# Graph network layer on one core: bucket counts in bf16, places filled in part by part, and layer norm for two node groups at a time

## The chip, the cores and the metric

One core of one Trainium2 chip. The metric is the device time of one execution in microseconds (us), the median of the runs shown.

## The reference

6,250 nodes carry 256 features, and 100,000 edges (src, dst, distance) are sorted by dst, not by src. With silu(v) = v·sigmoid(v):

```python
h = maximum(layernorm(x), 0)
rbf = exp(-0.5 * ((d[:, None] - centers) / (abs(widths) + 1e-5)) ** 2)
r = silu((rbf * env(d)[:, None]) @ rbf_w1 + rbf_b1) @ rbf_w2 + rbf_b2   # env: cosine, 0 from d = 10 on
W = silu(silu(r @ filt_w1 + filt_b1) @ filt_w2 + filt_b2) @ filt_w3 + filt_b3
agg = segment_sum((h[dst] @ node_w + node_b) * W, src)                  # 6250 rows
out = layernorm(h + agg) * ln_g + ln_b
result = x + out * sigmoid(out @ gate_w + gate_b)
```

## The kernel before

The text speaks of four stages. The engines' programs are written by hand and run in order; every dependency is a semaphore.

**Node stage.** Ten groups of five node tiles (640 rows). SP loads x into three slots (L457), each load behind h_ready of the group three before. VectorE takes the statistics, the root by Newton steps on 128x5 tiles (L1088 to L1119) and shift (L1129); ScalarE makes h (L708); TensorE transposes (L815) and multiplies by node_w (L830, the bias by L828); ScalarE writes the rows to hn_tab (L724). Between groups VectorE counts, for each of 49 buckets (128 nodes each), the edges of part 0 by source (`count`, L1002), splits three biases in bf16 parts (`biases`, L1141; TensorE waits for it before group 1, L856), prepares the edges' envelope (`phase`, `envelope`), and at g = 6 makes table 0 with TensorE (`tables`, L1005 and L833): where each bucket's rows begin in by_node. GpSimd then zeroes the last tile of 32 buckets and SP that of 17 (L617, L483); SP issues distances 2 and 3 behind its share (L535).

**Edge loop.** 49 iterations of 4 chunks (512 edges) on all engines at once. `step` on TensorE: z2 of chunks t and t-1 (L899), weights_of(0) of t-2 (L916, L919), z3 of t-1 (L938), weights_of(1). ScalarE applies Silu twice to each result. VectorE, in this order: product of t-3 (L1254), two remainders `rest2` (L1230), product of t-2, rest1 (odd k) or two `basis` (k = 2), then what was put between (below), then two `rest3` (L1237), for which the next weights_of(0) waits. GpSimd gathers h rows (L622) and scatters messages to by_node (L636): 32 indirect DMAs per iteration, a scatter behind the superchunk's targets (L1262, L1259), a gather behind the products of two superchunks before. VectorE's L1249 waits for a scatter.

A message goes to its place among the rows of its source's bucket. Until iteration 14 (part 0) VectorE works the places out per superchunk at odd k (`targets`, L1189 to L1204). For parts 1 to 3 (iterations 14 to 26, 27 to 37, 38 to 48; 208, 176 and 176 columns of the edge grid) it counts their 147 buckets in chunks 8 to 19 (L1295), makes their tables at the start of iteration 5 (L1041), and in iterations 5 to 11 fills all places, two buckets a step (L1298): one comparison over 560 columns, three scans, one predicated copy (`places_of`, L1056). What is put between stands here in the step:

```python
                sum_of(2)
                if k % 2 == 1 and a < FIRST[1]:
                    targets(n * 2 + k // 2, n, k // 2)
                if BULK[0] <= a < BULK[1]:
                    for i in range(2 * k, min(2 * k + 2, 7)):
                        places_of(b, b * 5)
                sum_of(3)
```

**Sums.** by_node is read back in quads (4 tiles), ring of three (L486), once SP has seen the scatters of a part land (`landed`). From iteration PH_IT = 16 on each iteration takes six quads: VectorE makes a pick matrix (L1210), TensorE multiplies (L878), VectorE adds to agg (L1219). 198 of 270 quads are summed so. SP zeroes unused tiles in iterations 2 to 5 (L521) and bucket ends in 6 to 26 (L530); src_c (L433), from which targets start at L1193, goes through the same queue.

**Last stage.** The other 72 quads, then layer norm, gate and output of ten groups (L1350).

## Time and profile before

| | us |
|---|---|
| median of 3 runs (2706.32 to 2711.46) | 2707.11 |
| the profiled execution, its own time | 2707.66 |
| its span, first to last instruction | 2705.9 |
| TensorE, VectorE, ScalarE, GpSimd busy | 2249.6, 1900.1, 1406.9, 1702.6 |

The span is read by stages. Here an iteration begins where ScalarE starts L749 of its first chunk: iteration 0 at 127.7 us, 1 at 165.6, 5 at 359.8, 16 at 921.8, 17 at 981.7, 27 at 1418.4, 36 at 1812.7, 48 at 2339.2. A window between two such times is an iteration or a run of them.

### The profile page before, as it was taken

The page shows a single profiled execution, that of the slowest core. Times are in us where ns is not written, and L with a number is a line of the kernel's source. Part 1 is how long each engine was busy: PE and PEld are TensorE (multiplying, and loading weights), DVE is VectorE, ACT ScalarE, POOL GpSimd, SP SyncE. Part 2 cuts the span into 40 slices and gives each one's busy share as a digit, 9 for nine tenths or more (in the row PEclk, how much of TensorE's full clock was granted, in tenths as well). Part 3 has the DMA queues.
Part 4 walks back from the last instruction along what each step waited for, and adds up shares of the span by engine and source line. Part 5 has one row for each costly group of instructions (what it writes and reads, how often), then busy time and mean ns, then how long its engine had stood idle before and what let it go on. Part 6 is the DMA issues. An engine that isn't in the chain of part 4 may idle for free. (4 is left out here: it accounts for less than half of the span.)

```text
span 2705.9 us, 53269 instructions
## 1 busy us (share of the span) xinstructions
PE 2249.6 (83%) x12110; PEld 1765.4 (65%) x12110; DVE 1900.1 (70%) x4411; ACT 1406.9 (52%) x2232; POOL 1702.6 (63%) x1611
## 2 busy tenths in 40 slices
PE   5687666666678699999999999999999999958866
PEld 4465555455566577777777777777777777746655
DVE  7367777777765377777776777777777777736688
ACT  4476444445467466666666565666666665510012
POOL 0457656566577777777777777777777777750000
PEclk9799778888799799999999999999999999979988
DMA  9746666333344567787776656566666656548833
GB/s 318 229 103 212 214 194 215 101 107 107 99 150 133 188 202 224 211 247 229 245 230 212 202 188 202 184 199 189 206 191 197 200 191 200 177 139 233 237 107 129
DMA packets 376715, 509.99 MB, mean 188 GB/s; under 512 B 69297, under 2 KB 299985, under 8 KB 376658
## 3 DMA queue, kind: packets, MB, share of 16 engines
q1 hardware_dynamic: 286130, 282.54, 36.0%
q0 software_dynamic: 76800, 213.16, 23.5%
q10 hardware_dynamic: 13728, 13.67, 1.5%
q8 instruction: 19, 0.31, 0.0%
q14 instruction: 38, 0.31, 0.0%
HBM read 316.58 MB, written 192.61 MB: 188 GB/s over the span
## 5 line engine op out<-in xcount | busy, mean ns | idle before, releaser
L636 POOL DMA_INDIRECT by_node<-work,target x784 | 855.2, 1091 | 360.2 <-issue 214.6
L622 POOL DMA_INDIRECT work<-hn_tab,dst_c x784 | 828.3, 1057 | 250.1 <-issue 212.5
L938 PE MATMUL z3a<-a_p,f_p 128*128 128x512 f32 x1176 | 408.0, 456 | 35.5 <-DVE a_p L1230 35.4
L1230 DVE TENSOR_TENSOR a_p<-stage,a_p 128x512 fp32r<-128x512 f32 x392 | 268.1, 692 | 227.4 <-ACT a_p L750 163.2
L919 PE MATMUL wa<-f_p,a_p 128*128 128x256 f32 x2352 | 394.7, 318 | 0.0
L767 ACT ACTIVATE stage<-z3a,fb_sb 128x512 f32<-128x512 f32 x196 | 134.7, 687 | 472.9 <-PE z3a L938 472.9
L919 PE MATMUL wb<-f_p,a_p 128*128 128x256 f32 x2352 | 357.6, 298 | 0.0
L919 PEld LDWEIGHTS wa<-f_p,a_p 128*128 128x128 f32 x2352 | 346.1, 213 | 15.6 <-issue 0.3
L938 PE MATMUL z3b<-a_p,f_p 128*128 128x512 f32 x1176 | 344.5, 402 | 0.0
L919 PEld LDWEIGHTS wb<-f_p,a_p 128*128 128x128 f32 x2352 | 313.7, 194 | 15.6
L938 PEld LDWEIGHTS z3a<-a_p,f_p 128*128 128x128 f32 x1176 | 227.6, 199 | 140.6 <-issue 59.4
L1237 DVE TENSOR_TENSOR a_p<-stage,a_p 128x512 fp32r<-128x512 f32 x392 | 265.1, 687 | 27.2 <-ACT a_p L768 21.5
L916 PE MATMUL wa<-bias_parts,ones_bf 96*128 96x256 bf16 x392 | 117.8, 300 | 198.0 <-DVE a_p L1237 149.9
L878 PE MATMUL cps<-x_sb,pick_all 128*128 128x256 f32 x792 | 216.7, 396 | 63.2 <-DVE pick_all L1210 59.2
L938 PEld LDWEIGHTS z3b<-a_p,f_p 128*128 128x128 f32 x1176 | 227.1, 193 | 54.0
L749 ACT ACTIVATE stage<-z2a,b_sb 128x512 f32<-128x512 f32 x196 | 134.8, 688 | 242.2 <-PE z2a L899 236.9
L1219 DVE TENSOR_TENSOR agg<-agg,cps 128x256 f32 x396 | 166.5, 420 | 102.7 <-issue 54.5
L878 PEld LDWEIGHTS cps<-x_sb,pick_all 128*128 128x128 f32 x792 | 135.5, 190 | 128.0 <-DVE agg L1219 58.7
L878 PE MATMUL z<-x_sb,pick_all 128*128 128x256 f32 x792 | 210.1, 387 | 0.7 <-DVE agg L1219 0.7
L1219 DVE TENSOR_TENSOR agg<-agg,z 128x256 f32 x396 | 166.2, 420 | 62.5 <-issue 31.2
L1210 DVE TENSOR_TENSOR pick_all<-x_sb,iota_f 128x512 f32<-128x512 int32 x270 | 185.0, 686 | 34.6 <-DMA x_sb<-by_node 34.4
L916 PEld LDWEIGHTS wa<-bias_parts,ones_bf 96*128 96x128 bf16 x392 | 40.0, 102 | 238.9 <-issue 220.6
(196 smaller groups left out, 3927.3 us busy)
## 6 DMA issues: line engine op xcount, KB each, us to landing
x_sb<-by_node SPq DMA_DIRECT2D x270, 528.0 KB
work<-dist SPq DMA_DIRECT2D x196, 128.0 KB
work<-env_d SPq DMA_DIRECT2D x196, 128.0 KB
by_node<-zeros SPq DMA_DIRECT2D x115, 132.0 KB, 3.1
by_node<-zeros SPq DMA_DIRECT2D x4, 3300.0 KB, 27.7
by_node<-zeros SPq DMA_DIRECT2D x49, 264.0 KB
x_sb<-x SPq DMA_DIRECT2D x20, 640.0 KB, 5.8
work<-hn_tab,dst_c POOLq DMA_INDIRECT x784
```

Source lines behind the costliest of these rows:

```text
L622: pool.indirect_dma_start(out=hn_g[q][j // 2][:, (j % 2) * HID:(j % 2 + 1) * HID], out_offset=None, in_=hn_tab, in_offset=bass.IndirectOff ...
L636: pool.indirect_dma_start(out=by_node, out_offset=bass.IndirectOffsetOnAxis(ap=target[q][:, j:j + 1], axis=0), in_=mrow[q][:, j, :], in_of ...
L749: act.activation(a2[0], z2[0][:], ACT.Silu, bias=b23_sb[:, 0:1])
L767: act.activation(a3[m], z3[m][:], ACT.Silu, bias=fb2_sb[:, m:m + 1])
L878: nc.tensor.matmul(bank[:, half * HID:(half + 1) * HID], pick[slot][:, e, :], ph[slot][:, e, 0:HID], start=not together or e % 2 == 0, sto ...
L916: nc.tensor.matmul(o, ones_bf[:], bias_parts[:, 0, :], start=True, stop=False)
L919: i = nc.tensor.matmul(o, a3_p[c2][ai][:, kk, tile * P:(tile + 1) * P], f3_p[wi][:, kk, :], start=False, stop=kk + term == 3)
L938: i = nc.tensor.matmul(z3[m][:], f2_p[wi][:, kk, m * P:(m + 1) * P], a2_p[c1][ai][:, kk, :], start=kk + term == 0, stop=kk + term == 3)
L1210: V.tensor_tensor(pick[slot], ph[slot][:, :, HID:HID + 1].bitcast(I32).to_broadcast([P, 4, P]), again(iota_f[:], 4, P), ALU.is_equal).then ...
L1219: V.tensor_tensor(node, node, bank[:, half * HID:(half + 1) * HID], ALU.add).then_inc(add_ready, 1 + together)
L1230: V.tensor_tensor(a2_p[k % 2][1][:, m, :], a2[m], a2_p[k % 2][0][:, m, :].bitcast(F32), ALU.subtract).then_inc(done, 1)
L1237: V.tensor_tensor(a3_p[k % 2][1][:, m, :], a3[m], a3_p[k % 2][0][:, m, :].bitcast(F32), ALU.subtract).then_inc(lo3_ready, 1)
```

## The change

- 78 quads of part 0 become 69, 66 of part 1 become 69: 264 in all. PH_IT is 17, so the loop still begins its sums three iterations behind part 0 and takes 192.
- Layer norm in pairs of groups, on 128x10 tiles; x is loaded straight into hg, where h will stand, all ten groups without a wait; the biases are split on GpSimd; GpSimd zeroes 21 bucket ends, SP 28; part 0's unused tiles are zeroed behind the last x load; table 0 is made in two pieces.
- Counting reads a bf16 copy of the bucket grid, by tensor_scalar with an accumulated result in place of scalar_tensor_tensor. Parts 1 and 2 are counted in chunks 4 to 19, 4 or 5 buckets at even and 8 at odd chunks; part 3 in iterations 5 to 13, two buckets at k = 1, 2, 3. Table 1 at iteration 5, tables 2 and 3 and the tile list at 14.
- Places are filled per part over two buckets at once: part 1 three pairs an iteration (k = 0 twice, k = 2) in iterations 5 to 13, part 2 two pairs (k = 0, k = 2) in 14 to 26, part 3 three pairs (k = 0, 1, 2) in 27 to 35.
- SP clears bucket ends of part 2 in 17 to 23 and of part 3 in 29 to 35, and waits for a part's scatters ahead of the reload of the first quad.

```diff
@@ -65,20 +65,22 @@
...
+QUADS = (69, 69, 57, 69)
 Q_FIRST = tuple(sum(QUADS[:g]) for g in range(4))
...
-PH_IT = FIRST[1] + 2
+PH_IT = FIRST[1] + 3
 PER_IT = 6
 RING = 3
 UNROLLED = 5
 AHEAD = 8
-N_POOL_ZERO = 32
-BULK = (UNROLLED, UNROLLED + 7)
+N_POOL_ZERO = 21
+HALF_WAY = FIRST[1]
+PAIRS = (NB + 1) // 2
+BULK = {1: (UNROLLED, 3), 2: (HALF_WAY, 2), 3: (FIRST[2], 3)}
...
         bias_parts = sb("bias_parts", [96, 3, HID], BF16)
...
-        in_bucket, so_far = [x_sb[:, i * (E_COLS - LATER):(i + 1) * (E_COLS - LATER)] for i in range(2)]
-        xg = groups(x_sb, 0)
...
+        TALLIED = (NB, 2 * NB, 3 * NB + 6 * (HALF_WAY - UNROLLED))
...
             def nodes(g, n, slot):
-                wait_past(sp, h_ready, g - 2)
-                sp.dma_start(xg[slot], x_v[g]).then_inc(x_in[slot], 16)
+                sp.dma_start(hg[g], x_v[g]).then_inc(x_in[g], 16)
                 if g == 0:
                     sp.dma_start(bucket, src_grid).then_inc(grid_in, 16)
-                if g == 1:
+                if g == 2:
                     sp.dma_start(dist_c, dist.rearrange("(p c) -> p c", p=P)).then_inc(dist_in, 16)
-                if g == 2:
+                if g == 4:
                     weights()
+                if g == N_GROUPS - 1:
                     sp.wait_ge(t_const, 2)
-                if 2 <= g < 6:
                     per = QUADS[0] - 2 * SPAN[0]
-                    sp.dma_start(tile_v[:, 8 * SPAN[0] + per * (g - 2):8 * SPAN[0] + per * (g - 1), :],
-                                 zeros_n.to_broadcast([P, per, ROW])).then_inc(zero_fix, 16)
+                    for i in range(4):
+                        sp.dma_start(tile_v[:, 8 * SPAN[0] + per * i:8 * SPAN[0] + per * (i + 1), :],
+                                     zeros_n.to_broadcast([P, per, ROW])).then_inc(zero_fix, 16)
...
                 src_of(n * 2, 0)
+                if part_done:
+                    landed(part_done)
                 reloads(0)
                 dst_of(n * 2 + 1, n, 1)
                 reloads(1, 2)
                 src_of(n * 2 + 1, 1)
-                if part_done:
-                    landed(part_done)
                 reloads(3)
...
                     clear_unused(g, it)
-            sp.wait_ge(win_ready, 4)
-            sp.dma_start(tile_d.rearrange("(p i) -> p i", p=P), win_i[:]).then_inc(win_out, 16)
-            sp.wait_ge(win_out, 16)
-            sp.dma_start(win_row, tile_d.rearrange("(a i) -> a i", a=1)).then_inc(win_in, 16)
             sp.wait_ge(tab_v, 4)
             for g in range(1, 4):
                 sp.wait_ge(later_fix[g - 1], 16 * 4)
             with sp.Fori(6, 13) as it:
                 two(it)
                 clear_last(1, it - 6)
-            with sp.Fori(13, PH_IT) as it:
+            with sp.Fori(13, 15) as it:
                 two(it)
-                clear_last(2, it - 13)
+            sp.wait_ge(win_ready, 4)
+            sp.dma_start(tile_d.rearrange("(p i) -> p i", p=P), win_i[:]).then_inc(win_out, 16)
+            sp.wait_ge(win_out, 16)
+            sp.dma_start(win_row, tile_d.rearrange("(a i) -> a i", a=1)).then_inc(win_in, 16)
+            with sp.Fori(15, PH_IT) as it:
+                two(it)
+            sp.wait_ge(tab_v, 6)
             landed(SPAN[0])
             for i in range(RING):
                 load(i, i)
-            with sp.Fori(PH_IT, 20) as it:
+            with sp.Fori(PH_IT, PH_IT + 7) as it:
                 two(it, True)
-                clear_last(2, it - 13)
-            with sp.Fori(20, 27) as it:
-                two(it, True)
-                clear_last(3, it - 20)
-            switch = [PH_IT + Q_FIRST[g] // PER_IT - 1 for g in (1, 2)]
-            with sp.Fori(27, switch[0]) as it:
...
+            switch = [PH_IT + (Q_FIRST[g] - RING) // PER_IT for g in (1, 2)]
...
             two(switch[0], True, part_done=SPAN[0] + SPAN[1])
-            with sp.Fori(switch[0] + 1, switch[1]) as it:
+            with sp.Fori(switch[0] + 1, switch[0] + 8) as it:
+                two(it, True)
+                clear_last(3, it - (switch[0] + 1))
+            with sp.Fori(switch[0] + 8, switch[1]) as it:
...
+            def biases():
...
+                pool.tensor_copy(bias_bf[:, 0], bias_rows[:, 0]).then_inc(bias_step, 1)
...
+            biases()
             pool.wait_ge(tab_v, 2)
             pool.wait_ge(zero_fix, 16 * 4)
             for b in range(N_POOL_ZERO):
...
-                    act.wait_ge(nrm_ready, g + 1)
-                    wait_past(act, t_ready, g - 2)
+                    act.wait_ge(nrm_ready, g // 2 + 1)
                     for t in range(G_T):
-                        i = act.activation(hg[g][:, t, :], xg[slot][:, t, :], ACT.Relu,
-                                           bias=shift[slot][:, t:t + 1], scale=rstd[slot][:, t:t + 1])
+                        i = act.activation(hg[g][:, t, :], hg[g][:, t, :], ACT.Relu,
...
+                totals(c, gs)
...
             def nodes(g, n, slot):
+                if g == 5:
+                    totals(0, (0,))
                 if g == 6:
-                    tables(0, (0,))
+                    places_before(0, (0,))
...
-            edge_loop(pe, step, 2, {UNROLLED: lambda: tables(1, (1, 2, 3)), PH_IT: lambda: None})
+            edge_loop(pe, step, 2, {UNROLLED: lambda: tables(1, (1,)), HALF_WAY: lambda: tables(2, (2, 3)), PH_IT: lambda: None})
...
+                V.tensor_copy(bucket_h, bucket).then_inc(t_const, 1)
...
+            def count(g, b, at, odd):
                 cols = slice(16 * FIRST[g], 16 * ENDS[g])
-                for b in buckets:
-                    at = g * NB + b
-                    wait_past(ve, tallied, at - 1)
-                    i = V.scalar_tensor_tensor((later_tally if g else tally)[at % 2][:, 0:8 * SPAN[g]], bucket[:, cols], float(b), ones_f[:, 0:8 * SPAN[g]],
-                                               ALU.is_equal, ALU.mult, accum_out=hist[:, at:at + 1]).then_inc(tallied, 1)
-            def tables(first, gs):
+                wait_past(ve, tallied, at - 1)
+                ve.sem_inc(ve_pass, 1)
+                V.tensor_scalar((later_tally if g else tally)[odd][:, 0:8 * SPAN[g]], bucket_h[:, cols],
+                                float(b) if isinstance(b, int) else iota_f[:, bass.ds(b, 1)], None,
+                                ALU.is_equal, ALU.add, accum_out=hist[:, bass.ds(b + g * NB, 1)]).then_inc(tallied, 1)
...
-                tables(1, (1, 2, 3))
+                tables(2, (2, 3))
...
-            def places_of(b, at):
-                V.tensor_scalar(in_bucket, bucket[:, LATER:E_COLS], iota_f[:, bass.ds(b, 1)], None, ALU.is_equal).then_inc(bulk_step, 1)
-                ve.wait_ge(bulk_step, at + 1)
-                for g in range(1, 4):
-                    cols = slice(16 * FIRST[g] - LATER, 16 * ENDS[g] - LATER)
-                    V.tensor_tensor_scan(so_far[:, cols], ones_f[:, 0:8 * SPAN[g]], in_bucket[:, cols], starts[:, g, bass.ds(b, 1)],
+            def places_of(g, pair, at):
+                cols = slice(16 * FIRST[g] - LATER, 16 * ENDS[g] - LATER)
+                n = 8 * SPAN[g]
+                wait_past(ve, bulk_step, at)
+                ve.sem_inc(ve_pass, 1)
+                for i in range(2):
+                    V.tensor_scalar(in_bucket[i][:, 0:n], place_all[:, cols], iota_f[:, bass.ds(pair * 2 + i, 1)], None, ALU.is_equal).then_inc(bulk_step, 1)
+                for i in range(2):
+                    ve.wait_ge(bulk_step, at + i + 1)
+                    ve.sem_inc(ve_pass, 1)
+                    V.tensor_tensor_scan(so_far[g][i][:, 0:n], ones_f[:, 0:n], in_bucket[i][:, 0:n], starts[:, g, bass.ds(pair * 2 + i, 1)],
                                          ALU.mult, ALU.add).then_inc(bulk_step, 1)
-                ve.wait_ge(bulk_step, at + 4)
-                ve.sem_inc(ve_pass, 1)
-                V.copy_predicated(place_all[:], in_bucket.bitcast(I32), so_far).then_inc(bulk_step, 1)
-                ve.wait_ge(bulk_step, at + 5)
+                for i in range(2):
+                    ve.wait_ge(bulk_step, at + 2 * i + 3)
+                    ve.sem_inc(ve_pass, 1)
+                    V.copy_predicated(place_all[:, cols], in_bucket[i][:, 0:n].bitcast(I32), so_far[g][i][:, 0:n]).then_inc(bulk_step, 1)
...
+            def two_groups(p):
+                for g in (2 * p, 2 * p + 1):
+                    ve.wait_ge(x_in[g], 16)
+                    stats(hg[g], (g % 2) * G_T, g % 2)
+                if p == 3:
+                    whole_tiles(0, (0,))
+                wait_past(ve, h_ready, 2 * p - 2)
+                both = slice(p % 2 * 2 * G_T, (p % 2 + 1) * 2 * G_T)
+                moments(2 * G_T, st_all[:, both], rstd_all[:, both], p * LN_STEPS)
+                V.scalar_tensor_tensor(shift_all[:, both], st_all[:, both, 0], -1.0, rstd_all[:, both], ALU.mult, ALU.mult).then_inc(nrm_ready, 1)
+                if p < 3:
+                    for b in range(COUNTED[p], COUNTED[p + 1]):
+                        count(0, b, b, b % 2)
+                if p == 1:
+                    phase()
+                if p == 3:
                     envelope()
...
-                    tables(0, (0,))
-                ve.wait_ge(x_in[slot], 16 * (n + 1))
-                wait_past(ve, h_ready, g - 2)
-                layernorm(slot, xg[slot], g * LN_STEPS)
...
-                if g == 0:
-                    grid()
-                if g < 5:
-                    count(0, range(10 * g, min(10 * g + 10, NB)))
-                if isinstance(g, int) and g == 1:
-                    biases()
-                if isinstance(g, int) and g == 2:
-                    phase()
-                if isinstance(g, int) and g == N_GROUPS - 1:
+                    first_places(0, (0,))
+                if p == 4:
                     small_weights()
...
-            N_COUNT = 4 * (UNROLLED - 2)
+            PER_STEP = [8 if t % 2 else 4 for t in range(16)]
+            PER_STEP[0] = PER_STEP[2] = 5
+            COUNTS = [range(sum(PER_STEP[:t]), sum(PER_STEP[:t + 1])) for t in range(16)]
+            LATE_COUNTS = {1: (0, 1), 2: (2, 3), 3: (4, 5)}
+            PAIR_AT = {1: {0: (0, 1), 2: (2,)}, 2: {0: (0,), 2: (1,)}, 3: {0: (0,), 1: (1,), 2: (2,)}}
             def step(t, n, k, a):
                 def sum_of(j):
@@ -1292,13 +1340,20 @@
                 sum_of(2)
                 if k % 2 == 1 and a < FIRST[1]:
                     targets(n * 2 + k // 2, n, k // 2)
-                if isinstance(t, int) and 8 <= t < 8 + N_COUNT:
-                    for at in range(3 * NB * (t - 8) // N_COUNT, 3 * NB * (t - 7) // N_COUNT):
-                        count(1 + at // NB, (at % NB,))
-                if BULK[0] <= a < BULK[1]:
-                    for i in range(2 * k, min(2 * k + 2, 7)):
-                        b = (n - BULK[0]) * 7 + i
-                        places_of(b, b * 5)
+                if isinstance(t, int) and t == 2:
+                    V.tensor_copy(place_all[:], bucket[:, LATER:E_COLS]).then_inc(bulk_step, 1)
+                if isinstance(t, int) and 4 <= t < 20:
+                    for at in COUNTS[t - 4]:
+                        count(1 + at // NB, at % NB, NB + at, at % 2)
+                for g, (first, per) in BULK.items():
+                    if first <= a < BULK_END[g] and k in PAIR_AT[g]:
+                        for i in PAIR_AT[g][k]:
+                            pair = (n - first) * per + i
+                            places_of(g, pair, pair * 6 + (PAIRS_BEFORE[g] * 6 + 1))
+                if UNROLLED <= a < HALF_WAY and k in LATE_COUNTS:
+                    for i in LATE_COUNTS[k]:
+                        b = (n - UNROLLED) * 6 + i
+                        count(3, b, b + 3 * NB, i % 2)
...
-            edge_loop(ve, step, 3, {UNROLLED: rest_of_tables, BULK[1]: lambda: None, FIRST[1]: lambda: None,
-                                    FIRST[1] + 1: lambda: None, PH_IT: first_picks})
+            edge_loop(ve, step, 3, {UNROLLED: lambda: tables(1, (1,)), HALF_WAY: rest_of_tables, FIRST[1] + 1: lambda: None,
+                                    PH_IT: first_picks, BULK_END[2]: lambda: None, BULK_END[3]: lambda: None})
```

## Rows read from the trace of the kernel before

**Rows 1.** Stages by windows; columns: window, length, busy of five engines (instructions), clock, DMA.
```profile
0.00:127.70 127.70, 75.16 (x369) 59.02 (x369) 77.59 (x383) 62.06 (x121) 24.30 (x48) 0.91 0.89 282
...
165.60:981.70 816.10, 580.85 (x3081) 457.94 (x3082) 574.90 (x1374) 431.08 (x673) 550.17 (x511) 0.85 0.50 156
981.70:1418.40 436.70, 417.84 (x2360) 330.48 (x2360) 315.18 (x640) 270.16 (x420) 340.97 (x315) 1.00 0.75 229
```
**Rows 2.** Windows of single iterations: 6, 13, 15, 16 and 30.
```profile
475.20:533.00 57.80, 37.13 (x188) 29.33 (x188) 44.36 (x86) 26.94 (x43) 35.43 (x33) 0.82 0.35 109
803.70:840.70 37.00, 32.25 (x188) 24.94 (x188) 24.46 (x51) 26.93 (x42) 28.47 (x29) 0.95 0.43 138
878.80:921.80 43.00, 36.20 (x188) 27.73 (x188) 18.85 (x34) 26.91 (x42) 33.24 (x33) 0.84 0.46 148
921.80:981.70 59.90, 43.10 (x237) 34.36 (x238) 32.05 (x65) 27.07 (x43) 46.49 (x45) 0.89 0.72 218
1549.10:1592.30 43.20, 41.54 (x236) 32.92 (x236) 31.41 (x65) 26.98 (x42) 33.75 (x32) 1.00 0.61 191
```
**Rows 3.** Groups of VectorE instructions: busy us, mean ns, idle before.
```profile
L1062 DVE TENSOR_TENSOR_SCAN x_sb<-ones_f,starts,x_sb 128x208 f32<-128x208 f32 x147 | 78.7, 591 | 7.1
L1002 DVE SCALAR_TENSOR_TENSOR stage<-pick_all,ones_f 128x176 bf16<-128x176 int32 (+1 forms) x147 | 41.3, 349 | 0.0
L1066 DVE COPY_PREDICATED place_all<-x_sb 128x560 f32<-128x560 int32 x49 | 38.6, 788 | 7.4 <-DVE x_sb L1062 6.7
L1058 DVE TENSOR_SCALAR x_sb<-pick_all,iota_f 128x560 f32<-128x560 int32 x49 | 25.5, 521 | 3.1 <-DVE place_all L1066 0.2
...
L1153 DVE COPY bias_parts<-agg 1x768 bf16<-1x768 bf16 x3 | 1.0, 350 | 0.1
```
**Rows 4.** Groups of GpSimd instructions in the window 880 to 921 us.
```profile
L636 POOL DMA_INDIRECT by_node<-work,target x16 | 16.6, 1040 | 4.9 <-issue 4.9
L622 POOL DMA_INDIRECT work<-hn_tab,dst_c x16 | 16.0, 1003 | 4.9 <-issue 4.9
```
**Rows 5.** What L1193 waited for: us, times.
```profile
  DMA src_c<-src_cols: 16.2, 2
```
**Rows 6.** VectorE's timeline around the tables (start us, us, what, idle before).
```profile
349.86 1.28 DVE L1237 TENSOR_TENSOR a_p<-stage,a_p 128x512 fp32r<-128x512 f32 x2
...
366.15 0.69 DVE L1254 TENSOR_TENSOR work<-wb,work 128x512 f32<-128x512 f32 x1 [0.17 <-issue]
```
**Rows 7.** Waits in the window 920 to 985 us: total, times, longest.
```profile
DVE pick_all L1210 <- DMA x_sb<-by_node: 14.6, 1, 14.6
```
**Rows 8.** VectorE's timeline in iteration 30: k = 0 (two), k = 1, k = 2.
```profile
1556.39 0.42 DVE L1219 TENSOR_TENSOR agg<-agg,z 128x256 f32 x1 [0.51 <-PE cps L878]
...
1558.13 0.68 DVE L1237 TENSOR_TENSOR a_p<-stage,a_p 128x512 fp32r<-128x512 f32 x1
...
1568.88 0.69 DVE L1210 TENSOR_TENSOR pick_all<-x_sb,iota_f 128x512 f32<-128x512 int32 x1
...
1580.81 0.69 DVE L1237 TENSOR_TENSOR a_p<-stage,a_p 128x512 fp32r<-128x512 f32 x1
```
**Rows 9.** TensorE's timeline beside it: weights_of(0) and, at 1569.70, the sums.
```profile
1559.85 0.27 PE L916 MATMUL wa<-bias_parts,ones_bf 96*128 96x256 bf16 x1
...
1569.70 1.12 PE L878 MATMUL cps<-x_sb,pick_all 128*128 128x256 f32 x4
...
1582.38 0.27 PE L916 MATMUL wa<-bias_parts,ones_bf 96*128 96x256 bf16 x1
```
**Rows 10.** Node stage, TensorE's timeline with the idle time before.
```profile
29.65 1.09 PE L815 MATMUL z<-ident,agg 128*128 128x128 f32 x4 [12.05 <-DVE bias_parts L1153]
...
82.03 1.12 PE L815 MATMUL z<-ident,agg 128*128 128x128 f32 x4 [9.10 <-ACT agg L708]
```
**Rows 11.** SP's timeline: its 17 bucket ends.
```profile
100.76 22.16 SPq L483 DMA_DIRECT2D by_node<-zeros  x17
```
**Rows 12.** ScalarE's timeline: the square of superchunk 3 waits for its distances.
```profile
135.13 0.72 ACT L694 ACTIVATE work<-work,neg_cen 128x512 f32<-128x512 f32 x1 [3.90 <-DMA work<-env_d]
```

145 lines of the change are left out of this document (82 added, 63 removed).

## The prediction

> **What bounds the kernel now.** I read the windows by stage first, then single iterations, then the timelines of the engines in each kind of iteration. The reader is to see that no engine bounds the whole span: the node stage takes 127.7 us, iterations 1 to 16 take 816.1, the iterations with sums 43.7 each (436.7/10) [rows 1]. With sums TensorE is busy 96% at the full clock: it is the bound there. The last stage is untouched but for names.
>
> Iterations 1 to 16 are the odd ones. One that fills places takes 57.8 us with VectorE busy 44.4; iteration 13, which does not, takes 37.0; iteration 15 takes 43.0 although VectorE has only 18.9 us of work [rows 2]. What holds it is GpSimd. Around 880 us it runs 32 indirect DMAs back to back, 16.6 + 16.0 us busy and 4.9 + 4.9 us between them: 42.4 us an iteration [rows 4]. So 37 us is not sustained; it is had when GpSimd has caught up during slow iterations. This floor decides what the faster filling can be worth: not 57.8 to 37, but 57.8 to about 43.
>
> **Filling the places.** Before, a bucket costs VectorE (25.5 + 78.7 + 38.6 us busy + 17.6 idle before)/49 = 3.27 us [rows 3], seven an iteration 22.9 us. The iteration is 20.8 us longer than iteration 13 [rows 2], so nearly all of it is paid: what stands between the second product and `rest3` delays `rest3`, for which TensorE's next weights wait. After, no row shows the short forms. A scan of 176 to 208 columns is there: 0.535 us. The comparison and the copy have only the 560 column rows, 0.52 and 0.79; by those a pair would be at most 2 x (0.535 + 0.52 + 0.79) = 3.7 us, and below it is two scans, 1.1 us. Length costs near 1 ns an element in the copy and half in the comparison, if they behave like the sums and remainders around them; I take 0.27 and 0.37: 2.3 us a pair of 176 columns, 2.5 of 208. An iteration of part 1 then has 7.5 us for pairs and 1.5 for six counts, 13.9 less than before. Taken off 57.8 that is 43.9; the floor is 42.4, and the nearest row, iteration 15, is 43.0 with the clock at 0.84, between the two levels of 1.2 and 2.4 GHz [rows 2]. I take 43.0 for iterations 1 to 16: 688 us, between 37.0 and 43.9 of the rows.
>
> **Counting.** A count of 176 or 208 columns costs 41.3/147 = 0.28 us [rows 3]. The bf16 form is in no row: above, 0.28 (no change); below, the 768 bf16 elements that a copy takes in 0.35 us make 200 columns vanish in the fixed part, some 0.15. I take 0.2, nearer the known form since it also reads an accumulator. 98 counts over 16 chunks are at most 1.6 us a step, beside `targets` at odd k; at even k they lie under idle time, and the 43.0 holds them. The trace has no accumulating tensor_scalar. The Trainium skill (SBUF — State Buffer, Who interferes with whom) leaves exactly the form that writes its accumulator out of the two-port modes, so that four elements a cycle would not be had; by that rule the count stays above 0.2, and the whole sum moves by under 5 us.
>
> **What is not removed.** `targets` waits 16.2 us for src_c [rows 5], since SP's queue holds the large clearing DMAs of iterations 2 to 5; these are as large as before (55 tile columns in place of 52). Part of it fills room that a 37 us iteration leaves under the floor: 10 us stay. The tables hold VectorE from 351.1 to 366.2, 15 us [rows 6]. One table at iteration 5 has a third of the matmuls, 6 us; two and the tile list at 14, 12 us: 18, of which 16 shows. SP's wait for the tile list moves to iteration 15, behind which src_c and dst_c queue; it is issued an iteration ahead, so I cost it at nothing, and at 5 us if that lead is gone. Iterations 1 to 16: 688 + 10 + 16 = 714 against 816.1: **-102 us**. Of the 816.1, iteration 16 had 59.9 for a wait of 14.6 us: VectorE's first pick waits for the first quads, issued behind seven clearing DMAs [rows 2, 7]. These no longer stand ahead of them, but the loads still come after SP's distances and `landed`; I take 8 us of wait, now in iteration 17: **+8**.
>
> **Filling under the sums.** Now the price of moving work. Iterations 17 to 26 get two pairs, 27 to 35 three: 20 + 27 = 47 pairs, 2.3 us each, 108 us of VectorE time in iterations where VectorE is busy 31.4 of 43.2 us and TensorE 41.5 [rows 2]. By shares it fits. By place it does not: the slack between VectorE and TensorE is short. `rest3` in k = 2 ends at 1581.5, TensorE uses it at 1582.38: 0.9 us [rows 8, 9]. The pick at the end of k = 1 ends at 1569.57, TensorE's sums start at 1569.70: none [rows 8, 9]. At k = 0 `rest3` ends at 1558.81 and is used at 1559.85, and VectorE waits 0.51 us behind the place of the pair: 1.5 us, with other short waits before it 1.8 [rows 8, 9]. TensorE has 1.7 us of idle time per iteration to catch up with [rows 2]. So a pair at k = 0 delays by 0.5 us, at k = 1 by 1.8, at k = 2 by 1.7: 10 x 2.2 + 9 x 4.0 = **+58 us**. Bounds: nothing (all in idle time) and 108 (each pair in full, as before in the filling iterations). The six quads fewer change nothing here: 32 iterations with sums behind iteration 16 before, 32 after.
>
> **Node stage.** TensorE idles 12.1 us for the biases and 9.1 when table 0 holds VectorE [rows 10]. Biases go to GpSimd, which does nothing then; five VectorE root chains are saved, and counts are shorter. The last product would come some 20 us earlier. But iteration 0 waits for SP: the distances of superchunks 2 and 3 stand behind SP's bucket ends, and ScalarE waits for the last of them to 135.1 us [rows 11, 12]. 17 ends take 22.2 us, 28 take 36.5. SP may begin some 26 us earlier (the envelope comes with the fourth pair, unless the 7 MB of part 0's zeros, now in one piece behind x, hold the queue): 26 less 14 leaves **-12 us**. Bounds: 0 and -24. If the biases on GpSimd are late, TensorE waits for them as before; its rows there show no elementwise work, so at worst the 12.1 us return.
>
> **The sum.** -12 - 102 + 8 + 58 = -48 us. The profiled execution took 2707.66, 0.6 above the median; the difference is applied to either: 2660.
>
> **Rivals.** (a) *The pairs hide.* VectorE's 12 us of idle time per iteration with sums takes them, TensorE loses under 0.4 us a pair: +18 in place of +58, 2620, and 2602 if nothing is lost. For it: iterations with `targets`, 3 us at odd k, are not longer than others. Against: there TensorE had slack. (b) *The pairs are paid in full or more*, slower than before: the rest of the sum is -106, so 47 pairs decide at 2.26 us lost each. At 2.3 us it is 2710; if a pair with its waits takes 2.8 us, as the upper bounds of its parts allow, 47 x 2.8 = 132 gives 2734. For it: in the filling iterations 22.9 us of work cost 20.8, and two picks an iteration are already late. Against: TensorE's stall ends as soon as its input is there, and VectorE's waits in k = 3 give it time back. (c) *GpSimd's floor does not hold*, the chain of 37 to 40 us does: 16 x 3 us less, 2612. Against: iteration 15. (d) *The change does not do what it says*: the count is no faster in bf16. That is 0.08 us a count, 196 buckets' worth at most 16 us if all were in the open; 2670, inside the range. (e) *SP's queue*: shorter iterations meet the same clearing DMAs, and src_c comes later by 5 us in each of four iterations: 2680.
>
> Comparisons in f32 with one source stand near GpSimd's issues: those rows have a mean of 1.04 us and gaps of 0.3 [rows 4]. The Trainium skill (the same page and section) says that a two-port VectorE instruction and GpSimd block each other whole; six comparisons of 0.3 us an iteration would add at most 1.8 us to the floor, 9 x 1.8 = 16 us in all, and the sum would be 2676.
>
> **Chances.** Forecast (within 25 us of 2660, with (d) and (e)) 0.5; (a) 0.2; (c) 0.12; (b) 0.1; a little of nothing 0.08. 8 in 10 lie from 2606, between (a)'s ends, to 2706, where (b) begins. A measurement of this kernel tells 0.2%, 5.4 us, from no change. Faster by more: (a), (c), the forecast and most of the rest, 0.87; within it 0.04; slower 0.09.
>
> **What would show it.** Right: iterations 5 to 13 at 42 to 44 us with GpSimd's indirect DMAs back to back; VectorE's L1249 waiting for scatters there; iterations 17 to 26 near 46 us, 27 to 35 near 48, 36 to 47 at 43.7; in them TensorE's weights_of(0) and sums waiting for `rest3` and picks; the pair near 2.3 us; no bias wait on TensorE, but ScalarE's second square still late. Wrong: iterations with pairs at 43.7 (then (a)); over 50 (then (b)); iterations 5 to 13 below 41 (then (c)); a first chunk later than 115 us. What would upset all of it is a wait that no row shows, such as SP's `landed`, now ahead of a reload in iterations 28 and 39, holding the ring: VectorE's picks would wait for by_node there.

## The result, and the profile after

Beside each other on one chip the kernel before takes 2711.46 us (median of 9 runs) and the changed one 2697.51 (median of 9, 2693.99 to 2706.92): ratio 0.9946, 95% interval 0.9927 to 0.9966. That is 14 us less, where 48 were forecast. The profiled execution after took 2705.84 us (span 2704.1, clock 0.942), at the slow end of its runs, and the one before was at the fast end of its own, so the two traces differ by only 2 us; stages are compared below, not ends.

Windows of the changed kernel. Columns: window, its length, busy time and count of TensorE's matmuls, its weight loads, VectorE, ScalarE and GpSimd, granted clock, DMA share, GB/s. They are the node stage, iteration 0, iterations 1 to 16, 17, 18 to 26, 27 to 35; then single iterations: 22 (two pairs), 29 and 32 (three pairs).

```profile
0.00:110.70 110.70, 71.07 (x369) 56.25 (x369) 65.72 (x312) 61.57 (x121) 26.68 (x45) 0.95 0.86 271
110.70:163.70 53.00, 25.71 (x121) 18.28 (x120) 18.68 (x38) 23.68 (x37) 11.99 (x13) 0.69 0.44 89
163.70:875.90 712.20, 540.47 (x3032) 423.03 (x3032) 501.05 (x1307) 430.82 (x673) 531.00 (x500) 0.90 0.53 168
875.90:932.30 56.40, 45.20 (x236) 35.83 (x236) 35.87 (x77) 26.98 (x42) 43.60 (x43) 0.91 0.68 205
932.30:1362.30 430.00, 381.89 (x2125) 298.94 (x2125) 316.85 (x685) 243.20 (x379) 304.86 (x291) 0.99 0.63 196
1362.30:1817.00 454.70, 394.77 (x2124) 311.48 (x2124) 334.05 (x738) 243.15 (x379) 301.37 (x288) 0.95 0.63 195
...
1123.90:1171.50 47.60, 42.15 (x236) 32.89 (x237) 35.08 (x77) 27.02 (x43) 33.46 (x32) 1.00 0.64 200
1459.70:1508.50 48.80, 41.94 (x236) 32.99 (x236) 37.04 (x83) 27.02 (x42) 32.76 (x32) 1.00 0.55 175
1611.80:1662.80 51.00, 44.74 (x236) 35.28 (x236) 37.18 (x83) 27.04 (x43) 33.86 (x32) 0.93 0.67 207
```

Iterations 1 to 16 took 816.1 [rows 1] and take 712.2: the 102 us foretold are there (104). The node stage ends 17 us earlier (127.7 before, 110.7), but iteration 0 grew from 37.9 to 53.0. And 18 to 26 take 47.8 us each instead of 43.7 [rows 1], 27 to 35 50.5: together with 17 (56.5 against 43.5, 6.6 of it a wait for the first quads) the iterations 17 to 35 are 110 us longer than before.

VectorE's timeline in iteration 29, k = 1, then at the jump back into iteration 32 (start, us, what, idle before and until what):

```profile
1480.13 0.42 DVE L1263 TENSOR_TENSOR agg<-agg,cps 128x256 f32 x1 [0.24 <-issue]
1480.48 0.53 DVE L1105 TENSOR_SCALAR x_sb<-place_all,iota_f 128x176 f32<-128x176 f32 x2
1481.04 1.06 DVE L1109 TENSOR_TENSOR_SCAN stage<-ones_f,starts,x_sb 128x176 f32<-128x176 f32 x2
1482.01 0.84 DVE L1114 COPY_PREDICATED place_all<-x_sb,stage 128x176 f32<-128x176 int32 x2
1483.43 0.42 DVE L1263 TENSOR_TENSOR agg<-agg,cps 128x256 f32 x1 [0.57 <-issue]
```
```profile
1616.16 0.69 DVE L1298 TENSOR_TENSOR work<-wb,work 128x512 f32<-128x512 f32 x1 [3.90 <-issue]
```

The pair is 2.4 us from its first start to its last end, as estimated (2.3). Behind it stand 0.57 us in which VectorE waits for nothing that is shown. The 3.90 us in the second fence are another thing: they stand before the product at the jump back of every iteration from 28 to 35 (3.1 to 4.2 us each) and at none from 18 to 26. The DMA queues of the changed kernel in 932 to 1362 us and in 1409 to 1817 us (packets, MB, share of 16 engines) have a row for it:

```profile
q14 instruction: 1, 0.01, 0.0%
...
q14 instruction: 42, 0.34, 0.3%
```

By its name that queue brings code: 42 packets of 8 KB in 8 iterations. The counts (groups of VectorE: busy us, mean ns) took 349 ns in the old form as a mean over two widths [rows 3]. The bf16 form takes 329 to 381 ns by width; run 3 compares the two forms width by width:

```profile
L1038 DVE TENSOR_SCALAR_CACHE_REDUCE terms<-pick_all 128x224 bf16<-128x224 bf16 x49 | 15.3, 381 | 0.2 <-DVE terms L1038 0.2
L1038 DVE TENSOR_SCALAR_CACHE_REDUCE stage<-pick_all 128x208 bf16<-128x208 bf16 x49 | 14.9, 364 | 0.2 <-issue 0.2
L1038 DVE TENSOR_SCALAR_CACHE_REDUCE stage<-pick_all 128x176 bf16<-128x176 bf16 x49 | 13.2, 329 | 0.0
```

In iteration 0 the profile shows SP's bucket ends, the distances of superchunks 2 and 3 behind them (last four below), and ScalarE's squares that wait for these:

```profile
75.83 37.71 SPq L492 DMA_DIRECT2D by_node<-zeros  x28
...
117.07 2.49 SPq L461 DMA_DIRECT2D work<-dist  x1
119.61 2.05 SPq L462 DMA_DIRECT2D work<-env_d  x1
121.70 1.72 SPq L461 DMA_DIRECT2D work<-dist  x1
123.46 2.30 SPq L462 DMA_DIRECT2D work<-env_d  x1
```
```profile
125.66 0.72 ACT L720 ACTIVATE work<-work,neg_cen 128x512 f32<-128x512 f32 x1 [13.65 <-DMA work<-env_d]
132.67 0.72 ACT L720 ACTIVATE work<-work,neg_cen 128x512 f32<-128x512 f32 x1 [6.29 <-DMA work<-env_d]
```

SP began its ends 25 us earlier than before [rows 11], but has 28 of them, 1.35 us each, and is through with them only 9.4 us earlier (113.5 against 122.9). The last distances were then issued at 1.7 to 2.5 us each, while GpSimd issued its gathers, and landed at about 132.

### The profile page after: what moved, and what is told of

Its sections match the earlier page's. It is cut to its first block and busy times, and to the rows that moved or that the text cites. A ratio compares the mean times of both kernels' runs of the same rounds, so it can differ in the third digit from the quotient of the medians.

```text
span 2704.1 us, 54160 instructions
## 1 busy us (share of the span) xinstructions
PE 2226.7 (82%) x12062; PEld 1745.0 (65%) x12062; DVE 1899.5 (70%) x4557; ACT 1406.1 (52%) x2232; POOL 1676.1 (62%) x1608
## 5 line engine op out<-in xcount | busy, mean ns | idle before, releaser
L662 POOL DMA_INDIRECT by_node<-work,target x784 | 834.5, 1064 | 376.8 <-issue 218.9
L972 PE MATMUL z3a<-a_p,f_p 128*128 128x512 f32 x1176 | 403.2, 452 | 40.0 <-DVE a_p L1274 39.9
L953 PE MATMUL wa<-f_p,a_p 128*128 128x256 f32 x2352 | 388.7, 315 | 0.0
L953 PEld LDWEIGHTS wa<-f_p,a_p 128*128 128x128 f32 x2352 | 340.6, 210 | 11.9 <-issue 2.2
L774 ACT ACTIVATE stage<-z2a,b_sb 128x512 f32<-128x512 f32 x196 | 134.9, 688 | 218.9 <-PE z2a L933 202.9
L1263 DVE TENSOR_TENSOR agg<-agg,cps 128x256 f32 x384 | 161.2, 420 | 97.2 <-issue 48.5
L766 ACT ACTIVATE stage<-z2a,b_sb 128x512 f32<-128x512 f32 x98 | 67.5, 689 | 265.8 <-PE z2a L903 265.3
L1263 DVE TENSOR_TENSOR agg<-agg,z 128x256 f32 x384 | 160.4, 418 | 63.8 <-issue 46.2
```

What stands on the lines that cost most here:

```text
L662: pool.indirect_dma_start(out=by_node, out_offset=bass.IndirectOffsetOnAxis(ap=target[q][:, j:j + 1], axis=0), in_=mrow[q][:, j, :], in_of ...
L774: act.activation(a2[0], z2[0][:], ACT.Silu, bias=b23_sb[:, 0:1])
L953: i = nc.tensor.matmul(o, a3_p[c2][ai][:, kk, tile * P:(tile + 1) * P], f3_p[wi][:, kk, :], start=False, stop=kk + term == 3)
L972: i = nc.tensor.matmul(z3[m][:], f2_p[wi][:, kk, m * P:(m + 1) * P], a2_p[c1][ai][:, kk, :], start=kk + term == 0, stop=kk + term == 3)
L1263: V.tensor_tensor(node, node, bank[:, half * HID:(half + 1) * HID], ALU.add).then_inc(add_ready, 1 + together)
```

## The experiments

Medians are of four executions, ratios against the kernel before on the same chip. Two kernels (runs 5 and 11) were run once.

**1. No pairs under the sums.**

```diff
-                    if first <= a < BULK_END[g] and k in PAIR_AT[g]:
+                    if g not in (2, 3) and first <= a < BULK_END[g] and k in PAIR_AT[g]:
```


> The changed kernel with no places filled for parts 2 and 3: their edges get made-up places, all different and inside their part, so that gathers, scatters, quads and sums stay as many as they were; the output is not the reference's. Theory (the pairs alone make the iterations with sums long): iterations 18 to 35 go back to 43.4-43.8 us with the granted clock at 1.00 in all of them, and the time falls by the whole 102 us that iterations 17 to 35 gained, to about 2595-2603. Rival (the pairs cost the 58 us of the prediction, and the rest comes from another part of the change, the order of SP's queue or the later start of the sums): iterations 18 to 26 stay near 45.5 us and 27 to 35 near 46.5, and the time is about 2640-2645.

The places of both parts are filled with made-up values instead, so the output is not the reference's; run 2 does so for part 3, runs 5 and 11 too.

2617.31 us, ratio 0.9631 (0.9609 to 0.9653): some 85 us under the changed kernel. Iterations 18 to 26 take 44.1 us on average, 27 to 35 44.3, most of them at a clock of 1.00, and iterations 17 to 35 together 90 us less than in the changed kernel. The pairs are the cause of most of the 110 us, but the 2595 to 2603 expected here were missed. Iteration 17 takes 55.1 us without any pair, 11.6 more than before, and 18 to 35 another 8 us more than before, since two iterations (26 and 30) took 47 us.

**2. Part 2's pairs only.** The same edit for part 3 alone.

> The changed kernel with places filled for parts 1 and 2, and none for part 3 (made-up places there, as in the run without any pairs under the sums; the output is not the reference's). Theory (each pair is paid at its place, and three in an iteration let the clock fall): iterations 18 to 26 stay at 47.8 us, 27 to 35 go from 47.2-51.9 to 43.7, the clock is 1.00 in them, and the time falls by some 60 us to 2635-2640. Rival (the clock falls in those iterations because the engines have been busy long, whatever the pairs): iterations 30 to 35 show a clock below 0.97 and 45 us or more, and the time falls by 45 us or less.

2650.46, ratio 0.9742 (0.9716 to 0.9768), 55 us less by the ratios (0.0204 of 2711) where some 60 were expected. Two-pair iterations stay at 47.6 on average; 27 to 35 take 43.5 with the clock at 1.00 in all nine. So the three-pair iterations lose 7.0 us each, the two-pair ones 4.3. Behind iteration 17 TensorE's clock falls in this run only once, to 0.96 in iteration 24, which has pairs. In run 1 it was 0.96 in iterations 26 and 30 without any, so pairs are not needed for it.

**3. The old count.**

```diff
-                V.tensor_scalar(tally, bucket_h[:, cols], b, None, ALU.is_equal, ALU.add, accum_out=hist[:, b])
+                V.scalar_tensor_tensor(tally, bucket[:, cols], b, ones_f, ALU.is_equal, ALU.mult, accum_out=hist[:, b])
```


> The changed kernel with every count in the old form, int32 against ones with a multiplication, over the same iterations. Theory (the bf16 form is no faster, 0.286 us a count of 208 columns against 0.281 before): each count stays within 0.02 us, and the time is that of the changed kernel within its spread, 2694-2707. Rival (the bf16 form saves something that its mean hides, as in 0.31 against 0.32 us at 224 columns, or lets GpSimd through): iterations 6 to 12 become 1 us longer each and the node stage 2 us, and the time is 10 us more.

2701.62, ratio 0.9934 (0.9911 to 0.9956), not to be told from the changed kernel's 0.9946. Its groups:

```profile
L1038 DVE SCALAR_TENSOR_TENSOR terms<-pick_all,ones_f 128x224 bf16<-128x224 int32 x49 | 15.6, 387 | 0.1
L1038 DVE SCALAR_TENSOR_TENSOR stage<-pick_all,ones_f 128x208 bf16<-128x208 int32 x49 | 15.2, 372 | 0.2 <-issue 0.2
L1038 DVE SCALAR_TENSOR_TENSOR stage<-pick_all,ones_f 128x176 bf16<-128x176 int32 x49 | 13.5, 336 | 0.0
```

bf16 and one operand fewer save 6 to 8 ns a count. Rival (d) of the prediction is true.

**4. Bucket ends.** `N_POOL_ZERO = 29` in place of 21.

> The changed kernel with 29 of the 49 bucket ends of part 0 on GpSimd's queue and 20 on SP's, in place of 21 and 28. Theory (the node stage's gain was lost in SP's queue: 28 ends took 37.7 us ahead of the distances of superchunks 2 and 3): SP is through its ends 10.8 us earlier, near 102.7 us, GpSimd's 29 end near 113 and do not hold its gathers at 115, iteration 0 falls from 52.9 to about 43 us, and the time falls by 8 to 11 us. Rival (the distances are late because all queues move the 7 MB of zeros and the table at that time): iteration 0 stays above 50 us and the time moves by less than 3 us.

2684.23, ratio 0.9865 (0.9839 to 0.9891). Iteration 0 in a window, and SP's timeline:

```profile
110.60:144.60 34.00, 26.27 (x120) 18.90 (x120) 18.61 (x38) 23.65 (x37) 17.28 (x18) 0.78 0.69 113
```
```profile
75.39 28.34 SPq L492 DMA_DIRECT2D by_node<-zeros  x20
104.65 0.52 SPq L461 DMA_DIRECT2D work<-dist  x1
...
109.05 0.60 SPq L462 DMA_DIRECT2D work<-env_d  x1
```

Iteration 0 falls by 19 us, and the time by 22 by the ratios, where 8 to 11 were expected. SP comes to the distances 9 us earlier, and now all eight loads are issued ahead of GpSimd's gathers at 0.6 us each: the squares wait 0.35 us instead of 20. What the theory lacked is the slow issuing that went with the gathers; no run changes the gathers alone.

**5. One pair, at seven places.** `places_of` for one pair on a row that nobody reads, at different k, cut in three, behind sum 5, or with sum 3's register loaded first ("loaded"). Each place is tried from the iteration named on:

```diff
+            TRIALS = {27: (0, "whole"), 30: (1, "whole"), 33: (2, "whole"), 36: (3, "whole"),
+                      39: (1, "thirds"), 42: (1, "last"), 45: (1, "loaded")}
```

> The changed kernel without part 3's places (made-up ones; the output is not the reference's), and in their stead one pair an iteration on a row beside them: in iterations 27 to 29 at its place in k = 0, 30 to 32 in k = 1, 33 to 35 in k = 2, 36 to 38 in k = 3, 39 to 41 in k = 1 in three parts (comparisons before sum 3, scans before sum 5, copies behind it), 42 to 44 in k = 1 whole behind sum 5, 45 to 47 in k = 1 at its place but with sum 3's window loaded ahead of the pair. An iteration with no pair takes 43.5 us. Theory (the slack is the same as in the prediction, and a pair is 2.95 us there since the next sum's window is loaded only behind it): k = 0 costs 1.2 us, k = 1 2.4, k = 2 2.3, k = 3 over 1.5; in thirds under 1; with the window loaded first 0.5 less than k = 1, 1.9. Rival (the price does not depend on the place, VectorE is the bound through its chain): all of k = 0 to 3 within 0.3 us of 2.0, and in thirds as much. Second rival (slack as predicted): 0.5, 1.8, 1.7.

Last or middle iterations of the loops k = 0, 2, 3, in thirds (k = 1) and behind sum 5, in windows:

```profile
1449.50:1494.40 44.90, 41.79 (x237) 32.91 (x237) 33.41 (x71) 27.00 (x42) 33.46 (x33) 1.00 0.61 191
1738.40:1784.00 45.60, 41.88 (x236) 32.95 (x236) 33.26 (x71) 26.98 (x42) 33.38 (x32) 1.00 0.71 222
1876.60:1922.10 45.50, 41.43 (x236) 33.11 (x236) 33.56 (x71) 27.02 (x42) 32.66 (x31) 1.00 0.60 181
2012.90:2056.30 43.40, 41.57 (x237) 33.09 (x237) 33.92 (x71) 27.02 (x43) 33.63 (x33) 1.00 0.64 198
2099.90:2146.10 46.20, 41.96 (x236) 32.98 (x236) 33.92 (x71) 27.04 (x43) 34.08 (x34) 1.00 0.64 188
```

With 43.5 us for an empty iteration a pair costs 1.4 to 1.8 at k = 0 (three iterations), 2.1 at k = 2 and 2.0 at k = 3, the last two from one iteration each at a clock of 1.00; their neighbours, at clocks of 0.93 to 0.96, took 47.1 to 48.9 us. That is more than the slack of [rows 8, 9] told for k = 0 (0.5), and within the scatter hardly a matter of the place. Cut in three it costs nothing (43.4 us twice). The loops at k = 1 and behind sum 5 can't be read for the place: VectorE stood 4.4 and 5.0 us, 3.6 and 3.9 us at their jumps back, the others did not. That k = 1 took up to 53.7 us was expected by no theory. The one with the window loaded first (45.6 and 46.5 us at clocks of 0.96 and 0.93) settles nothing.

**6. Part 2 before the sums.**

```diff
+            FILL = {(5, 14): (1, 0, 3, {0: (0, 1), 2: (2,)}),
+                    (14, 17): (2, 27, 8, {0: (0, 1), 1: (2, 3), 2: (4, 5), 3: (6, 7)}),
+                    (17, 18): (2, 51, 1, {0: (0,)}),
+                    (18, 31): (3, 52, 2, {0: (0,), 2: (1,)})}
```
Each entry is (first iteration, end): (part, pairs done before, pairs an iteration, which of them at which k).

> The changed kernel with part 2's places filled in iterations 14 to 16, eight pairs each and one in 17, and part 3's in iterations 18 to 30, two each; 27 pairs under sums in place of 47. Theory (pairs in iterations that GpSimd's DMAs set are nearly hidden, pairs under sums cost 2 us, three in one iteration let the clock fall): iterations 14 to 16 grow by 12 us in all for 18 pairs more, 18 to 30 stay at 47.8 us with the clock at 1.00, 31 to 35 fall to 43.4, and the time falls by 41 us of pairs and 18 of clock less 12, to 2650-2660. Rival (a pair without sums is paid in full, 2.4 us): 14 to 16 grow by 43 us and the time is 2680-2690.

2674.73, ratio 0.9848 (0.9827 to 0.9869): 14 to 16 grow by 15 us for 18 pairs, of which iteration 17 gives 8 back (48.5), since its wait for the first quads lay in them. 18 to 30 take 47.6 on average. By the traces iterations 18 to 35 save 46 us and 14 to 17 cost 7; 36 to 47 and the last stage took 9 more, and the changed kernel's profiled run lies 8 us over its median. So the medians differ by 23 us where some 40 had been expected: the two-pair iterations are as dear as they were, and 13 of them are left.

**7. The window's register first.**

```diff
+                    third = window(tile_of(n, k, 3))
                     places_of(g, pair, ...)
-                sum_of(3)
+                sum_of(3, third)
```


> The changed kernel with the window of sum 3 loaded into its register ahead of each pair in place of behind it. Theory (the 0.57 us between a pair's last copy and sum 3 are the load, and they are paid): the gap goes to about 0.1 us, iterations 18 to 26 become 47.8 - 2 x 0.5 = 46.8 us, 27 to 35 1.4 us shorter each, and the time falls by 20-24 us. Rival (the gap is the wait for the copy's result, or lies in idle time): the iterations stay within 0.3 us and the time within the changed kernel's spread.

2680.35, ratio 0.9862 (0.9845 to 0.9878), some 23 us less by the ratios. VectorE's timeline, k = 2 of iteration 21:

```profile
1102.50 0.84 DVE L1114 COPY_PREDICATED place_all<-x_sb,stage 128x176 f32<-128x176 int32 x2
1103.24 0.41 DVE L1267 TENSOR_TENSOR agg<-agg,z 128x256 f32 x1
```

The gap is gone, and 18 to 26 take 46.6 us in place of 47.8: the load, which stands behind the pair's last wait in VectorE's program, cost 0.6 us a pair there and 0.4 in 27 to 35 (49.2 in place of 50.5). It is part of the price, and the smaller one.

**8. The pair in three parts.** The same pairs, the same k; `fill(0)` issues the comparisons, `fill(1)` the scans, `fill(2)` the copies.

```diff
-                            places_of(g, pair, at)
-                sum_of(3)
+                fill(0)
+                sum_of(3)
...
+                fill(1)
                 sum_of(5)
+                fill(2)
```


> The changed kernel, same pairs in the same iterations and the same k, but under the sums a pair is cut in three: its comparisons stay before sum 3, its scans come before sum 5, its copies behind it. The same instructions. Theory A (a pair is paid because its 2.4 us stand as one lump before the remainders of a3; in the run with one pair an iteration the thirds cost nothing): iterations 18 to 26 fall from 47.8 to 43.5-44. Theory B (on top of that, a loop body of VectorE with three pairs is so long that its code is fetched again at the jump back: packets of the instruction queue and 3.1 to 4.1 us without work before the product, in each of iterations 28 to 35 of the changed kernel and in none of 18 to 26): that stall stays here, and 28 to 35 take 46.5 to 48 us; the time falls by 60 to 70 us to 2630-2640. Rival to B (the stall follows from late inputs): 28 to 35 fall to 44 us too and the time is near 2605.

2624.15, ratio 0.9643 (0.9606 to 0.9679), 82 us less than the changed kernel by the ratios. Iterations 22 and 32:

```profile
1102.20:1146.40 44.20, 41.62 (x236) 32.94 (x236) 34.62 (x77) 27.07 (x43) 34.14 (x34) 1.00 0.70 219
1549.90:1596.00 46.10, 41.97 (x236) 32.93 (x236) 36.55 (x83) 27.02 (x42) 34.19 (x33) 1.00 0.74 228
```

VectorE does nearly the same work as before the cut (34.6 us against 35.1 in a two-pair iteration) and the iteration is 43.2 to 44.4. With three pairs it is 46.3, VectorE still stands 3.4 to 5.0 us at each jump back, and the clock stays at 1.00. Both theories hold; the gain is larger than the 60 to 70 us expected. Part of it is run 7's: no sum's register is loaded behind the wait for a copy here.

**9, 10. All together.** As in `FILL` above, but (14, 17): four pairs, (17, 24) and (24, 37): two; thirds; 29 ends on GpSimd. The tenth also moves the clearing:

```diff
             with sp.Fori(2, 6) as it:
                 two(it)
-                for g in range(1, 4):
-                    clear_unused(g, it)
+                clear_unused(1, it)
...
+            with sp.Fori(6, 10) as it:
+                two(it)
+                clear_last(1, it - 6)
+                clear_unused(2, it)
```


> Thirds as in the run before, and: four pairs of part 2 in each of iterations 14 to 16, two an iteration in 17 to 23, part 3's two an iteration in 24 to 36, so that no loop with sums has three pairs; 29 bucket ends of part 0 on GpSimd. Theory (A and B, and the node stage's 18 us): iterations 18 to 36 take 43.5-44 us each with the clock at 1.00 and no packets of the instruction queue, iteration 0 34 us, 14 to 16 at most 8 us more; the time is 2585-2600. Rival (the thirds only helped where there was one pair an iteration): 18 to 36 stay above 45.5 us and the time is 2625 or more.

> The run before, and in SP's queue the clearing of part 2's and part 3's unused tiles moved from iterations 2 to 5 to 6 to 9 and 10 to 13. Theory (src_c is late in iterations 3, 4 and 6, 34 us in all, since those DMAs stand ahead of it): iterations 3, 4 and 6 fall from 55, 56 and 51 to 43-46 us, part of it is given back where the bytes now go, and the time falls by 15 to 25 us. Rival (the same bytes cost the same time anywhere, or GpSimd's floor of 42.4 us holds already): less than 5 us.

2604.11, ratio 0.9577 (0.9546 to 0.9608), and 2581.78, ratio 0.9498 (0.9467 to 0.9528). The ninth was expected at 2585 to 2600. In it 24 to 36 take 43.2 to 44.6 us, but 18 to 23 take 45.7 to 46.6 with the stall at the jump back (4.0 to 4.5 us): the same two-pair body that never stalled in the changed kernel. "No packets" was wrong, and with it the idea that the length alone decides. In the tenth VectorE waits only 0.4 us for src_c, where the changed kernel had 38.1 us in iterations 3 to 6; iterations 3, 4 and 6 take 39.9, 50.7 and 44.2 in place of 54.8, 56.2 and 51.3, and 7 to 12 stay at GpSimd's floor: 22 us in the median.

**11. Code without work.**

```diff
                 sum_of(5)
+                for _ in range(PADDING.get(a, 0)):
+                    ve.sem_inc(ve_pass, 1)
```


> The changed kernel without part 3's places (made-up ones; the output is not the reference's) and without any pair from iteration 27 on; in their stead VectorE gets increments of a semaphore that nobody waits for, behind sum 5 of every k: 6 each in iterations 30 to 32, 12 in 33 to 35, 18 in 36 to 38, 24 in 39 to 41, 36 in 42 to 44. Theory B (the code's length alone makes VectorE fetch at the jump back): from some length on, at the latest with 36, packets of the instruction queue appear in every iteration and VectorE stands 3 to 5 us before its product at each jump back, with no scan or copy in the loop; below that iterations stay at 43.5 us. Rival (the fetch has to do with the pairs' own instructions, registers or waits): no packets in the middle of any of these loops, and at most the increments' own time.

Windows of loops with 6, 12, 18, 24 and 36 increments a step:

```profile
1578.40:1622.10 43.70, 41.82 (x237) 33.13 (x238) 31.77 (x65) 27.06 (x43) 33.95 (x33) 1.00 0.78 237
1665.90:1717.20 51.30, 42.94 (x237) 33.96 (x237) 31.37 (x65) 27.04 (x42) 37.65 (x37) 0.93 0.69 215
1857.30:1904.30 47.00, 43.28 (x236) 33.92 (x236) 30.92 (x64) 27.07 (x43) 34.31 (x35) 0.96 0.63 183
1948.10:1991.50 43.40, 41.74 (x237) 33.07 (x237) 31.01 (x65) 26.98 (x42) 33.32 (x32) 1.00 0.65 194
2079.40:2130.30 50.90, 43.48 (x236) 34.09 (x236) 30.61 (x65) 27.07 (x43) 32.69 (x33) 0.93 0.58 167
```

With no scan or copy in it a loop stalls at 12, 18 and 36 increments and does not at 24 (43.4 us, so the increments' own time is not what is paid). So the stall is code, but longer is not always worse: where the body lies counts as well.

**12 to 14. Moving the code.** In the trace every loop's VectorE instructions can be counted between two jumps, registers and semaphores included (307 with two pairs, 327 with three, 267 with none), and the loops put one behind the other. 20 loops of four kernels fit one rule, found from them: in blocks of 128 instructions, a body that reaches into a fourth block stalls. It was tested by 57, 100 and 50 instructions run once ahead of the sums:

```diff
             def first_picks():
+                for _ in range(57):
+                    ve.sem_inc(ve_pass, 1)
```


> The run with the cleared tiles moved, and 57 increments of a semaphore that nobody waits for on VectorE, run once ahead of its first pick, where it waits anyway. They move the loops with sums by 57 instructions. Theory (a loop body that reaches into a fourth block of 128 instructions is fetched again at each jump back): by the count of the traces the body of iterations 17 to 23 starts at 76 of a block without the shift and at 5 with it, and 5 + 307 stays within 384; that of 24 to 36 moves from 0 to 57 (364) and that of 37 to 47 from 52 to 109 (376): no loop stalls, iterations 18 to 23 fall from 45.9 to 43.5 us, and the time falls by 14 to 17 us to about 2565. Rival (the stall comes from what the loop does or what lies ahead of it, not from where its code lies): 18 to 23 stay at 45.5-46 and the time stays at 2582.

> The same with 100 increments. Theory (blocks of 128 instructions): the body of iterations 17 to 23 starts at 48 (355: no stall, 43.5 us), that of 24 to 36 at 100 (407: it stalls, 3.5 to 5 us before the product, 45.5-46 us in iterations 25 to 36 that took 43.5 without the shift), that of 37 to 47 at 24 (291: no stall). The stalls move from 6 iterations to 12, and the time rises by 12 to 20 us against the run without a shift, to about 2597. Rival: nothing moves, 2582.

> The run with the cleared tiles moved, shifted by 50 increments in place of 57 or 100. Theory (blocks of 128, unshifted starts 84, 8 and 60): the bodies end at 6 + 307, 58 + 307 and 110 + 267 = 377, all within 384; no loop with sums stalls, iterations 18 to 47 take 43.2 to 44 us each at a clock of 1.00, and the time is 14 to 17 us under the 2582 of the unshifted kernel, about 2566. Rival (the rule is chance): some loop stalls, and the time is 2580 or more.

Shifted by 57: 2604.92, 0.9564 (0.9548 to 0.9579); by 100: 2606.42, 0.9573 (0.9555 to 0.9591); by 50: 2572.3 (2561.52 to 2573.83), 0.9452 (0.9432 to 0.9472). One window each of 17 to 23, 24 to 36 and 37 to 47 shifted by 57, then of the first two shifted by 100:

```profile
1062.20:1105.40 43.20, 41.46 (x236) 33.08 (x236) 34.80 (x77) 27.03 (x42) 33.45 (x33) 1.00 0.72 221
1588.00:1632.50 44.50, 41.90 (x237) 33.07 (x237) 35.44 (x78) 27.05 (x42) 34.58 (x33) 1.00 0.77 245
1863.10:1909.80 46.70, 41.98 (x237) 32.97 (x237) 31.68 (x65) 27.05 (x42) 33.71 (x33) 1.00 0.59 181
```
```profile
1063.60:1106.80 43.20, 41.42 (x236) 33.10 (x236) 34.95 (x77) 27.00 (x42) 33.45 (x33) 1.00 0.72 219
...
1611.60:1658.80 47.20, 41.96 (x236) 32.96 (x236) 34.80 (x77) 27.00 (x42) 33.22 (x32) 1.00 0.72 223
```

Five of the six loops did as foretold, down to the stall that moved into 24 to 36. The sixth, an empty body that had been put 8 instructions under the limit, stalled (3.5 to 5.8 us a jump), and the time was 18 us above the tenth run's by the ratios where 14 to 17 less were expected. Shifted by 100 the time was 20 us above the tenth run's by the ratios, as expected (12 to 20). With the first block's start moved by 8 all 26 loops fit. The shift by 50, chosen by that, has no stall in any loop with sums and takes 12 us less than the tenth run by the ratios (14 to 17 expected). It is the fastest kernel of the study, 151 us under the one before.

**15. The change itself, its three-pair loop moved.** 80 increments once ahead of iteration 27.

> The changed kernel as it is, with 80 increments of a semaphore that nobody waits for between VectorE's loops of iterations 17 to 26 and 27 to 35, run once. Theory (the three-pair body starts at 74 of a block in the changed kernel, 74 + 327 is over 384, shifted it starts at 26 and ends at 353): no stall at the jump back, iterations 28 to 35 take 43.5 us + 3 x 1.7 to 2.1 = 48.6 to 49.8 in place of 50.3 to 51.9, with the clock at 0.97 or 1.00, and the time falls by 12 to 25 us from 2697, to about 2680. Rival (three lumps of a pair lengthen the iteration and let the clock fall by themselves): 28 to 35 stay within 0.5 us of 51.

```profile
1608.50:1656.80 48.30, 43.34 (x237) 34.44 (x238) 37.61 (x83) 27.08 (x43) 33.65 (x33) 0.96 0.70 216
```

This is iteration 32; the instruction queue brings 3 packets in 1395 to 1800 us, where it brought 42 in the changed kernel's loop. 2692.24, ratio 0.9893 (0.9863 to 0.9923), 14 us less than the changed kernel by the ratios. No stall; iterations 28 to 35 take 47.7 to 49.3 us, 48.4 on average in place of 51.0: 21 us less, of which iteration 27 loses 6 (53.4 against 47.2), in which the 80 increments run. The clock there is still 0.96 or 0.93 without a stall, and was 1.00 in run 8 with one, so here it goes with the three lumps; run 11, with stalls and no pairs, shows that lumps are not the only way to 0.93.

## Why the prediction missed

**Iterations 1 to 16** sum to the forecast, 712.2 against 714, and its main step holds: GpSimd's floor (7 to 11 take 41.3 to 43.2 us, with its DMAs 0.3 us apart in 9 to 11). Rival (c) falls. That the sum is met within 2 us is luck, for sizes on either side cancel. The waits for src_c were 13.0, 11.1, 10.3 and 3.7 us where 10 in all had been left, so rival (e) had the right wait. Against it iterations 1, 2 and 15 took 36.3, 40.4 and 36.7 where all sixteen had been put at 43.0; 1 and 2, which fill nothing, had taken 36.4 and 39.4 before.

**The count** was taken at 0.2 us and takes 6 to 8 ns less than in the old form (run 3), so nearly what it took. The Trainium skill (SBUF — State Buffer, Who interferes with whom) leaves the accumulating form out of the two-port modes; by that rule the trace agrees, 364 against 372 ns at 208 columns. The time did not move by it (run 3).

**The first pick** waits 6.6 us in iteration 17, and 8.7 in run 1, where 8 had been taken; the iteration is 11.6 us longer than before even without pairs (run 1).

**The node stage** is the first miss: -12 forecast, -2 had. The first chunk did begin 17 us earlier. The step that failed is "26 less 14 leaves 12": SP was through with its ends 9.4 us earlier (25 less 15.5), but the distances behind them were now issued at up to 2.5 us each while GpSimd issued its gathers, and the last square began only 2.5 us earlier (132.7 against 135.1). The term left out is these 7 us. Run 4 gets 19 us back by moving eight ends.

**Filling under the sums** is the miss that matters: 47 pairs at 58 us forecast, 1.2 each, and some 90 paid, 1.9 each (run 1, iterations 17 to 35; 85 by the ratios, which count six pairs of 14 to 16 too). That is nearer to rival (b)'s 2.26, from which the kernel would have been slower. Of the 110 us, 12 are iteration 17's and 8 are the rest that run 1 did not remove. The terms themselves had no full working: with 2.3 us a pair, slack of 0.9 at k = 2 and none at k = 1 would leave 1.4 and 2.3, where 1.7 and 1.8 were taken. The parts of what was paid, by the runs (they overlap and do not add up):
- The slack of [rows 8, 9] was read as if each pair could use it. A pair at k = 0 was given 1.8 us of cover and had 0.6 to 1.0 (run 5: 1.4 to 1.8 lost of 2.4); k = 2 lost 2.1, in one iteration, where 1.7 was taken.
- 0.4 to 0.6 us a pair are no work of the pair: sum 3's window is loaded into a register only behind the pair's last wait (run 7). The trace of before has such short "issue" gaps, but no row priced this one.
- 8 x 2.6 = 21 us are VectorE's code, fetched again at the jump back of the three-pair loop (run 15 without, runs 11 to 14 for the rule). No step had it, and the profile of before gave no warning: 38 packets on the instruction queue in the whole execution, against 82 after.
- The clock fell to 0.97 in iteration 28 and 0.93 in 30 to 35, where TensorE was busy 44.5 to 44.8 us in place of 41.9. It is back at 1.00 in run 8, where the same pairs stand in thirds.

The lump was what made VectorE's time count. "By shares it fits, by place it does not" was right; what was not asked is whether the place could be cut. The 12 us of idle time of VectorE in iteration 30 of the kernel before are 28 gaps of 0.9 us or less and one that could hold a whole pair, ahead of the first rest2 of k = 2:

```profile
1573.39 0.69 DVE L1230 TENSOR_TENSOR a_p<-stage,a_p 128x512 fp32r<-128x512 f32 x1 [2.81 <-ACT a_p L750]
```

No run put a pair there.

What stays open: why iterations 26 and 30 of run 1 took 47 us, and how much of each run's spread is the clock; the price of a pair at k = 1, since the loops of run 5 that tried it stalled or ran at a lower clock. Whether the biases on GpSimd alone gave the 17 us of the node stage wasn't tried.

## What to carry to other kernels

Slack between two engines is a property of a place, and was short at nearly every place here: work moved under another engine's time should be cut to the length of the gaps before its total is compared with the idle share. Count what a moved step issues on every queue and what those DMAs will stand beside then, not only how many there are. And where an engine's program is a long unrolled loop, look at the instruction queue of the DMA page before and after: a body that grew, or was only moved, can fetch its code in every iteration.

## What the hardware showed that was not expected

VectorE stands at a loop's jump back when the body's instructions reach into a fourth block of 128: 2.5 to 5.8 us, and up to 9.5 in one loop of run 11 (its own increments included), with 8 KB packets on the instruction queue (42 in 8 iterations of the changed kernel, 3 in run 15's loop). 31 loops of eight kernels (267 to 411 instructions) fit it: 9 stall, 22 do not, the nearest on either side at 377 and 384 instructions from the start of the first block. Counted over all seventeen kernels, all 58 loops with sums that jump back fit, 14 of them with a stall, and the nearest are 381 and 384. Five of the 31 (runs 14 and 15) were foretold after the start of the blocks had been corrected; that start and the size of a block were fitted to the loops. The Trainium skill (Advanced Engine Details and Errata, ISA Cache) gives 32 KB in two lines of 16 KB, 256 instructions; by two blocks of 256, wherever they start, at least four of the 31 loops come out wrong, and packets of 8 KB are what the trace has, so here the measurement decides. The page's remark that the size can be set for each engine may be why; no run here shows it.

A register that is loaded behind a wait of VectorE for its own result cost 0.4 to 0.6 us, though the load needs nothing of that result. And TensorE's granted clock averaged 0.93 of 2.4 GHz in the changed kernel's iterations 30 to 35 (51.4 us each, three lumps and the stall), 1.00 in its iteration 29 (48.8 us, the same work and stall), and 1.00 in run 8's iterations of 46.3 us with the same stall and the pairs in thirds.
